# Reordering ScalarE, TensorE and VectorE in the middle of a four-image pipeline (scan block, self-attention, mixture of experts)

**Profiler page.** The page is one execution under the profiler, slowest core; times in us unless marked ns, Lnnn a source line. Parts: engine busy times, 40 slices in busy tenths (PEclk is TensorE's granted clock), DMA queues, the critical chain, the costliest instruction groups (busy, mean ns, idle before and its releaser), DMA issues.

```text
span 340.3 us, 3590 instructions
## 1 busy us (share of the span) xinstructions
PE 286.6 (84%) x1055; PEld 124.7 (37%) x1055; DVE 247.1 (73%) x506; ACT 153.6 (45%) x302; POOL 16.1 (5%) x18
## 2 busy tenths in 40 slices
PE   4799998986599998878999967899998669794666
PEld 3534433332323234336323233453234236321544
DVE  7554999924569998299999975999999387404380
ACT  1648907124763501576743027666411234762132
POOL 7000300000200000002000000010000000000000
PEclk9999999999879997679999979799999769998569
DMA  6100000000000000000000000000000000000000
GB/s 187 24 0 3 0 0 0 1 0 0 1 2 0 0 2 1 0 2 1 32 0 0 0 0 0 0 0 33 0 0 0 1 0 2 31 0 0 2 0 32
DMA packets 4343, 3.02 MB, mean 9 GB/s; under 512 B 2276, under 2 KB 3432, under 8 KB 4328
## 3 DMA queue, kind: packets, MB, share of 16 engines
q1 hardware_dynamic: 4328, 2.84, 2.8%
HBM read 1.79 MB, written 1.05 MB: 8 GB/s over the span
## 4 chain that ended last, share of the span: by engine, by line
PE 42%; DVE 39%; issue 12%; ACT 6%; DVEq 1%; POOL 0%; POOLq 0%; ACTq 0%
PE pC L549 6%; PE pA L502 5%; PE pB L502 5%; PE pD L723 4%; PE pB L622 3%; PE pC L688 3%; PE pC L557 2%; PE pB L648 2%; DVE ln_p L1067 2%; PE pC L747 2%; DVE hs L999 2%; DVE hs L1000 2%; DVE hs L989 2%; DVE bu L975 2%; DVE q L1024 2%
## 5 line engine op out<-in xcount | busy, mean ns | idle before, releaser
L400 ACT ACTIVATE probs<-pD 128x512 f32<-128x512 f32 x64 | 37.6, 594 | 32.0 <-PE pD L679 31.6
L622 PE MATMUL pB<-hs,center 128*128 128x512 f32 x64 | 42.7, 818 | 0.0
L688 PE MATMUL pC<-probs,v 128*64 128x512 f32 x128 | 34.5, 616 | 1.4 <-ACT probs L400 1.0
L678 PE MATMUL pD<-keys_hl 128*128 128x512 f16 x64 | 24.8, 388 | 2.9 <-DVE keys_hl L1092 2.6
L723 PE MATMUL pD<-ident,xpad 128*128 128x128 f32 x128 | 21.5, 317 | 4.5 <-issue 1.9
L679 PE MATMUL pD<-keys_lh,keys_hl 128*128 128x512 f16 x64 | 24.3, 380 | 0.0
L423 ACT ACTIVATE probs<-pD 128x512 f32<-128x512 f32 x32 | 18.0, 595 | 12.9 <-PE pD L723 12.9
L1144 DVE TENSOR_TENSOR xpad<-xpad,gate 128x512 f32<-128x512 f32 x32 | 20.5, 687 | 4.1 <-PE pD L723 3.7
L723 PEld LDWEIGHTS pD<-ident,xpad 128*128 128x128 f32 x128 | 16.5, 162 | 14.1 <-issue 13.7
L549 PE MATMUL pC<-xpad,wconv_pair 128*128 128x512 f32 x48 | 21.5, 598 | 0.1
L622 PEld LDWEIGHTS pB<-hs,center 128*128 128x128 f32 x64 | 12.1, 196 | 24.8 <-issue 22.2
(11 more groups left out here) (204 smaller groups left out, 522.6 us busy)
## 6 DMA issues: line engine op xcount, KB each, us to landing
x_tok<-in_x_dram SPq DMA_DIRECT2D x4, 256.0 KB, 3.8
out_dram<-x SPq DMA_DIRECT2D x3, 256.0 KB, 2.0
out_dram<-x SPq DMA_DIRECT2D x2, 128.0 KB, 1.8
cw_pair<-in_L_conv_conv_w_dram SPq DMA_DIRECT2D x2, 96.0 KB
cw_last<-in_L_conv_conv_w_dram SPq DMA_DIRECT2D x1, 192.0 KB
w_in<-in_L_conv_w_in_dram SPq DMA_DIRECT2D x2, 64.0 KB
expert<-in_L_ffn_expert_w_dram SPq DMA_DIRECT2D x2, 64.0 KB
bias_blk<-in_L_ffn_expert_b_dram SPq DMA_DIRECT2D x8, 2.0 KB
```

Source lines behind the costliest of these rows:

```text
L400: act.activation(probs[:, m, half(hh)], pD[:, half(u % 2)], ACT.Exp, scale=KEY_SCALE ** -2, accum_out=o_s[:, m, hh:hh + 1]).then_inc(s["pr ...
L622: last = pe.matmul(pB[:, half(hh)], center[:], views[k][:, hh * H // 2:(hh + 1) * H // 2, :], start=first, stop=False)
L678: pe.matmul(bank, own, keys_hl[:, half(hh)], start=True, stop=False)
L688: last = pe.matmul(pC[hh * C:hh * C + C, 0:HALF], v1[:, m, 0:C], probs[:, m, half(hh)], start=m == 0, stop=m == J - 1)
```

**Old kernel.**

| what | value |
|---|---|
| median of 3 runs | 339.9 us (339.69 to 342.2) |
| the profiled execution, its own time | 341.99 us |
| its span in the trace | 340.3 us |
| mean granted TensorE clock | 0.918 |
| TensorE busy (matmul) | 286.6 us (84%) |
| VectorE busy | 247.1 us (73%) |
| ScalarE busy | 153.6 us (45%) |
| GpSimd busy | 16.1 us (5%) |
| chain that ended last, by engine | PE 42%, DVE 39%, issue 12%, ACT 6% |
| VectorE idle ahead of line 1126, 4 times, for ScalarE's line 414 | 18.1 us |

**Task.**

```python
x = x + conv_block(_gn(x))            # w_in, 3x3 depthwise conv, silu, 4-direction selective scan,
                                      # layer norm over 128 inner channels, * silu(z), @ w_out
t = t + attention(_ln_t(t))           # softmax(x x^T) x over the image's 1024 tokens
t = t + moe(_ln_t(t))                 # 8 experts, the best 2 of the router's softmax

# inside the scan block
delta = softplus(dts @ w_dt + b_dt)
h = h * exp(delta * A) + (delta * u) * B ;  y = (h * C).sum() + D * u      # four orders of the pixels
y = (y - mu) * rsqrt(var + eps) * ln_w + ln_b ;  y = y * silu(z) ;  y @ w_out
# inside the experts' layer
top_p, top_i = top_k(softmax(x @ router_w + router_b), 2)
out = sum_k top_p[k] * (x @ expert_w[top_i[k]] + expert_b[top_i[k]])
```

**Patch.** No operation is added or removed; the order changes on three engines. On ScalarE, the two reads of the delta rows (`Abs`, `Relu`) become a function of their own and stand, with the gates' exponential, ahead of the inner square; the softplus exponential comes ahead of the inner logarithm; the copies of the state rows come after the first two gated slots, and the copy of the projection after four slots. On TensorE, the next image's delta rows stand ahead of the direct term, the state rows after two transposed slots, and projection and its transposes come later among the slots. On VectorE, six slots are gated ahead of the inner norm (before: two), and the first softplus correction comes after all eight.

```diff
@@ ScalarE
-            def softplus_exp(b):
+            def softplus_args(b):
                 act.wait_ge(s["dt_made"], b + 1)
                 act.activation(sp_abs[:], pD[:], ACT.Abs, bias=b_dt_c).then_inc(s["softplus_parts"], 1)
                 act.activation(sp_pos[:], pD[:], ACT.Relu, bias=b_dt_c).then_inc(s["pos_ready"], 1)
+
+            def softplus_exp(b):
                 act.wait_ge(s["softplus_parts"], 3 * b + 1)
                 act.activation(sp_exp[:], sp_abs[:], ACT.Exp, scale=-1.0).then_inc(s["softplus_parts"], 1)
...
                 router_inputs(b)
+                if more:
+                    softplus_args(b + 2)
+                gates(b)
                 inner_squares(b + 1)
-                inner_log(b + 1)
-                gates(b)
-                inner_exp(b + 1)
                 if more:
                     softplus_exp(b + 2)
-                    states(b + 2, pA)
+                inner_log(b + 1)
+                inner_exp(b + 1)
                 gate_columns(b)
                 gated_tokens(b, 0, 2)
+                if more:
+                    states(b + 2, pA)
+                gated_tokens(b, 2, 4)
                 projected(b + 1)
-                gated_tokens(b, 2, 6)
-                gated_tokens(b, 6, J)
+                gated_tokens(b, 4, J)
@@ TensorE
                 logits(b)
+                if more:
+                    delta_rows(b + 2)
                 direct(b + 1)
                 variance(b + 1)
-                if more:
-                    delta_rows(b + 2)
-                    next_bc_rows(b + 2)
                 gate_columns(b)
                 if more:
                     pe.wait_ge(s["pos_ready"], b + 3)
                 turned(b, 0)
                 turned(b, 1)
+                if more:
+                    next_bc_rows(b + 2)
+                turned(b, 2)
+                turned(b, 3)
+                biases(b)
                 projected(b + 1)
-                turned(b, 2)
-                biases(b)
-                projected_tokens(b + 1)
-                turned(b, 3)
                 turned(b, 4)
                 turned(b, 5)
+                projected_tokens(b + 1)
                 turned(b, 6)
                 turned(b, 7)
@@ VectorE
                 direct(b + 1)
                 gates(b)
-                gated_tokens(b, (0, 1))
+                gated_tokens(b, (0, 1, 2, 3, 4, 5))
                 inner_norm(b + 1)
-                gated_tokens(b, (2, 3, 4, 5))
+                gated_tokens(b, (6, 7))
                 if more:
                     softplus_low(b + 2)
-                gated_tokens(b, (6, 7))
                 biased(b)
```

More of the change, by code:

```diff
@@ L434, in _ @@
             ahead(1)
+            softplus_args(0)
             softplus_exp(0)
@@ L443, in _ @@
             act.preload_act_table_set(EXP_LN)
+            softplus_args(1)
             softplus_exp(1)
```

**Estimate beforehand.** The steps were taken as bound by a chain of dependences, not by any engine's work. 2 x 2.7 us for loop steps plus 4 us for the last gave 9.4, cut to 6.4: 333.5 us, range 329.5 to 338.5.

**Outcome.** Run time went down by 3.2%.

The changed kernel takes 329.86 us (median of 4 runs, 327.78 to 330.97) against 339.84 us for the kernel before (now of 4 runs). The ratio, estimated from the single runs, is 0.9683 with a 95% interval of 0.9615 to 0.9752, so the kernel is faster by some 10.8 us (the two medians differ by 10.0 us). The profiled execution took 330.7 us.

A forecast was written before the change was run, and what follows sets the result against it.

The forecast's parts named there:

- What bounds the middle of a step: Where the change acts: a chain of dependences bounds the steps, not any engine's sum of work; VectorE idles 5.32 us.
- The mechanism in the loop steps: Loop step: gates' exponential about 3.5 us earlier, direct term ends near 203.8, square 0.8 us later, norm 0.7 us earlier.
- The loop steps' term: Both loop steps: token norm begins near 217 us in place of 219.7, gaining 2.7 us in each.
- The last step's term: Last step, without delta rows: turned projection no longer waits for late slots, gaining 4 us.
- the discount: Whole sum: two thirds of 9.4 us taken, 6.4 us, for new small waits on ScalarE's longer list.
- The other side: Loop steps: direct term and variance stay slow behind delta rows, inner norm 3.5 us later, 343 us; over 1% slower: 0.04.

The follow-up runs named there:

- the filler kernel: Changed kernel plus four matmuls of the delta rows' shape, product unread, ahead of the last step's direct term; ratio to the kernel before 0.9570.

**Why the prediction was right and wrong.**

The kernel became faster by 10.8 us (ratio 0.9683, 0.9615 to 0.9752), where 6.4 us were forecast, 333.5 us with a range from 329.5 to 338.5. The median of 329.86 lies just inside that range; the faster time that the ratio gives, 339.84 x 0.9683 = 329.07 us, lies just outside.

**The main cause.** (A step b handles the attention and experts of image b and the scan of image b+1; steps 0 and 1 are the loop, step 2 is the last. Its middle is meant here, from VectorE's start on the attention output to the addition that starts the next token norm.) The new orders let the gating of six token slots, with the transposes of the first ones, fill the time in which the inner norm's chain (square, variance, logarithm, exponential) runs on the other engines. In the kernel before, VectorE waited 5.3 us for the gates' exponential in the middle of a step (7.5 us in step 0) and then still had slots to gate when the norm's projection had been turned. TensorE, for its part, did the experts' bias product between the projection and its transposes, which now comes ahead of the projection. In the changed kernel, the token norm starts 3.5 to 3.7 us behind the projection's start in every step, before 6.6 to 6.8 us: 9.30 us of the 11.66 us that the middles of the three steps lost. In each step some 1.5 us of this are the earlier transposes and 1.5 to 1.6 us the gating that is out of the way.

The early delta rows, the order of the slots and VectorE's six slots are each needed. With the delta rows alone put back behind the variance, the ratio to the kernel before was 0.9968; with VectorE's order alone put back, 1.0067; with TensorE's and ScalarE's order of the slots alone put back, 1.0258. With only the early delta rows added to the kernel before it was 0.9984, and with only the early gates' exponential and the six slots 1.0396, as VectorE then waited 5.55 us for pD, the tile that delta rows and transposes share. The early exponential was not put back by itself, so that it is needed too is argued and not shown.

**What bounds the middle of a step: right.** It was called a chain of dependences with room on every engine. VectorE's busy time stayed the same (247.1 and 246.5 us), and the waits went. A better clock alone is not the cause: the kernel with only the early delta rows had the changed kernel's mean granted clock, 0.938, and a span of 338.3 us against 329.0.

**The mechanism in the loop steps: right up to the norm.** It was said that the gates' exponential would run 3.5 us earlier, the direct term would end some 0.4 us later, the square 0.8 us later, and the norm would still start 0.7 us earlier. Counted from VectorE's start on the attention output (183.70 us in the changed kernel, 189.70 before), in the second step the exponential ran 3.48 us earlier, the direct term ended 0.34 us later, the square started 0.73 us later, and the norm started 0.71 us earlier. The token norm was expected near 217 us in place of 219.7, 2.7 us earlier, and started 3.68 us earlier. Near 217 is what comes out if only the slots leave the turned projection's way (217.97 less 0.7). That the turned projection would itself end sooner behind the projection's start, 3.49 us in place of 4.95, as the bias product leaves its place between them, was missed.

**The loop steps' term: too small.** It was 2 x 2.7 us, and the two steps gave 5.60 and 3.68 us. One part is the earlier transposes just named, by which even step 1, where the clock was as forecast, gave 1.0 us more than 2.7. The other is that step 0 was priced like step 1. In step 0 of the kernel before, direct term and variance both ran at a granted clock of 0.50, 3.78 us each; with the delta rows ahead, which took TensorE's wait, variance ran at 1.00 and took 1.98 us. These 1.80 us are nearly the whole difference between the two steps (5.60 - 3.68 = 1.92). The forecast had read its rows in step 1, where variance already took 1.99 us, and that hid it. The difference is no chance of one profile: in step 0, variance took 3.78 us in the three profiled kernels without delta rows ahead of it, and 1.98 us in the five with them.

**The last step's term: too large.** It was 4 us, and 2.38 came. The wait for the gates' exponential, 5.32 us, went, and 3.18 us were gained behind the projection. But direct term and variance took 3.78 us each, against 3.41 and 1.98 before: 2.2 us given back to the clock. With four matmuls put ahead of them, read by nobody, they took 2.08 and 1.98 us and the step went from 27.33 to 25.60 us.

**The step that failed: the discount.** The terms added up to 9.4 us, and a third was taken off, because "new small waits on ScalarE's longer list eat some" (two thirds of 9.4 are 6.3; 6.4 was written). No such wait was found beyond the later square, which was already in the sum. In all three steps of the changed kernel VectorE stood idle 0.20 to 0.27 us ahead of the norm, and the addition that starts the token norm followed its input by 0.04 to 0.16 us; in step 1 the six slots were gated in 3.70 us without a break. The three middles gave 11.66 us. The allowance of 3 us had no row behind it, and it is the largest part of the 4.4 us by which the forecast fell short. That the sum without it comes near the measured gain is in part luck: the loop steps gave 9.28 us where 5.4 were summed, the last step 2.38 where 4 were.

**The other side: right to be feared little.** It was that direct term and variance would stay at the slow pace behind the delta rows, 343 us. In both loop steps the delta rows took the slow pace themselves (3.65 and 3.68 us) and the two products behind them ran in 1.88 to 1.98 us.

The Trainium skill's page "TensorE: Matmul & The Clock Gate", section "What's actually happening", says of the matmuls that run at the lower clock when a kernel starts that their number is "run-variable", for the same kernel. These traces show the like in the middle of a kernel: the delta rows of step 0, in the same order of TensorE's work, took 3.65 us in the changed kernel's profile and 1.98 us in that of the filler kernel, whose code is the same up to there. The two clock terms of 1.80 and 2.2 us above are therefore those of the profiled executions; how they are spread over the runs, 327.78 to 330.97 us, was not tried.

**What to carry to other kernels.**

A long wait on one engine is a price only together with what stands behind it in that engine's list and in the others'. Here the exponential that ended the 5.3 us wait was moved early, and six slots were gated ahead of the norm, without the rest of the change: the wait was gone and the kernel was 4% slower, because six slots ahead of the norm need a free PSUM tile, and that needs another product and its reads to come early. Follow one buffer (here pD) through all engines before moving a queue's items, move the producers, readers and users together, and test a reorder as a whole before judging its parts. When a forecast follows a chain to its end, ask of each link not only whether its engine is free, but also what that engine's list holds between the link and the one before it. When a chain of small products is latency-bound, look at the granted clock of each occurrence of the stretch, not of one: useful work moved into TensorE's wait just ahead of it can pay twice. And take a discount off a sum only for a wait that can be named.

**What the runs showed of the hardware that was not expected.**

In all eight profiled kernels, TensorE ran small router products (16 matmuls of 8 columns) ahead of the norm's chain, and in a step without delta rows it then waited 0.8 to 1.6 us for the direct term's input. There are 13 such steps. The direct term (4 matmuls of 128 x 512, f32) took 2.89 to 3.78 us in every one of them, and variance, after one more wait of 1.1 us, 3.57 to 3.78 us in eight and 1.98 us in five. In the 11 steps with four matmuls of the delta rows' shape put ahead of the direct term, it took 1.88 to 2.08 us in ten and 2.74 us in one, and variance 1.98 us in all. Four such matmuls that nobody reads, 3.53 us long, made the last step 1.73 us shorter. The four matmuls in front took 1.98 us in five of the 11 steps and 2.86 to 3.68 us in the others, so in some steps they took over the slow stretch and in others there was none.

Without them, which level variance gets is not told by the code of the step alone. The last step of the kernel with only the early delta rows has the same code as before, and took 31.86 us against 29.71, with both products at the lower level (3.78 and 3.76 us against 3.41 and 1.98). Whether work moved elsewhere did this or the difference from one execution to the next stays open.

In the kernel with the delta rows put back behind the variance, the norm's input was ready at 206.88 us, and VectorE stood idle until 209.79 us for the slot that was next in its list. The Trainium skill's page "PSUM — Partial Sum Buffer", section "Engine vs sequencer instructions", says "ScalarE/VectorE/GpSimdE queues are strict FIFO"; the trace agrees. That is why each of the orders above sets the time.
